# The first token's gate logits of batch 0 on TensorE instead of on one partition of VectorE

## The edit

Before, the three logits of the first token are made on one partition: a product of 1,536 elements and a sum over them. After, TensorE multiplies the first tile of `xs[0]`, 128 columns at a time, with a matrix that picks row 0, so that the first token comes to lie with its features on the partitions (in PSUM, repeated over 128 columns); VectorE copies this to SBUF as `x0T`; and four fp32 matmuls with 3 columns each sum up the logits. The constant `gwt` is loaded on 128 partitions instead of one. All rows of the result are alike; row 0 is used.

```diff
-R_STRENGTH, R_RATIO, R_EXP, R_RANK = 33, 39, 42, 45
+R_STRENGTH, R_TOKEN, R_LOGITS, R_RATIO, R_EXP, R_RANK = 33, 34, 39, 39, 42, 45
...
-        (gwt,), _ = region(a_end, [("gwt", [P, P, HT, E], F32)])
+        (gwt,), _ = region(a_end, [("gwt", [P, HT, E], F32)])
...
-            sp.dma_start(gwt[0:1],
-                         dram["gwr"][:, :, 0:E].rearrange("(o p) h e -> o p h e", o=1)).then_inc(s_rcd, 16)
+            sp.dma_start(gwt[:], dram["gwr"][:, :, 0:E]).then_inc(s_rcd, 16)
...
-            def first_logits(b):
-
-                x0 = xs[b][0:1, 0, :].rearrange("o (h p) -> o p h", p=P)
-                step(tt(prod[0:1], gwt[0:1], x0[:, :, :, None].to_broadcast([1, P, HT, E]), ALU.mult))
-                step(nc.vector.reduce_sum(rt0[0:1, 0:3], prod[0:1].rearrange("o p h e -> o e (p h)"), AX.X))
+            def first_token():
+
+                dve.wait_ge(s_x0, 1)
+                nc.vector.tensor_copy(flat(x0T), ps[:, ROUTE, :]).then_inc(s_x0r, 1)
...
-                step(tt(rt0[0:1, 3:6], rt0[0:1, 0:3], base0[0:1, 0, :], ALU.add))
+                dve.wait_ge(s_l0, 1)
+                step(tt(rt0[0:1, 3:6], ps[0:1, ROUTE, 16:16 + E], base0[0:1, 0, :], ALU.add))
...
-                        first_logits(0)
+                    if b and i == R_TOKEN + 1:
+                        first_token()
...
+            def first_token():
+
+                pe.wait_ge(s_lnout, 4 * LN["A1", 0] + 1)
+                for h in range(HT):
+                    last = mm(ps[:, ROUTE, tok(h)], xs[0][:, 0, tok(h)], row0[:], start=True, stop=True)
+                last.then_inc(s_x0, 1)
+
+            def first_logits():
+
+                pe.wait_ge(s_x0r, 1)
+                pe.wait_ge(s_rcd, 48)
+                for h in range(HT):
+                    last = mm(ps[:, ROUTE, 16:16 + E], x0T[:, h, :], gwt[:, h, :], start=h == 0, stop=h == HT - 1)
+                last.then_inc(s_l0, 1)
...
+                        if b and 6 * gg + u == R_TOKEN:
+                            first_token()
+                        if b and 6 * gg + u == R_LOGITS:
+                            first_logits()
                         if b and 6 * gg + u == R_RATIO:
                             ratio_sums(0, ROUTE)
```

More of the change, by code:

```diff
@@ L312, in post_ln_layers @@
         assert m_end <= p_end
-        (gwt,), _ = region(a_end, [("gwt", [P, P, HT, E], F32)])
-        (prod, gb, awt, asum, asum2, wsum, rat, base0, rt0, rk0, idx), m_end = region(p_end, [
-            ("prod", [P, P, HT, E], F32), ("gb", [P, 2, E], F32), ("awt", [P, 2, T], F32),
+        (gwt,), _ = region(a_end, [("gwt", [P, HT, E], F32)])
+        (x0T, gb, awt, asum, asum2, wsum, rat, base0, rt0, rk0, idx), m_end = region(p_end, [
+            ("x0T", [P, HT, P], F32), ("gb", [P, 2, E], F32), ("awt", [P, 2, T], F32),
             ("asum", [P, T], F32), ("asum2", [P, 2], F32), ("wsum", [P, 2, T], F32), ("rat", [P, 2], F32),
@@ L389, in post_ln_layers @@
         s_cos, s_xb, s_xb0 = sem("a1_x_cos"), sem("a1_residual_bias"), sem("a0_residual_bias")
+        s_x0, s_x0r, s_l0 = sem("m_first_token"), sem("m_first_token_read"), sem("m_token_logits")
         s_rcd, s_gwd, s_b2d = sem("m_route_const_dma"), sem("m_const_dma"), sem("m_bias_dma")
```

## The program it belongs to

```python
# h: (2, 512, 512), the output of the second attention layer after its layer norm
vision_len = int(s * 0.3)
text_strength = mean(abs(h[:, vision_len:, :]), axis=(1, 2))
vision_strength = mean(abs(h[:, :vision_len, :]), axis=(1, 2))
ratio = text_strength / (vision_strength + 1e-8)          # one number for each batch
gate_logits = concatenate([h, ratio], axis=-1) @ gate_w + gate_b      # gate_w: (513, 3)
gate_scores = softmax(gate_logits)
top_val, top_idx = top_k(gate_scores, 2)
for i in range(2):
    j = top_idx[:, 0, i]                                  # by the first token of each batch
    moe_out += top_val[..., i:i + 1] * expert_out[j, batch_idx]
```

## Baseline

| | before |
|---|---|
| median of 3 runs | 686.0 us (685.12 to 690.7) |
| the profiled execution | 682.36 us |
| its span in the profile | 680.7 us |
| TensorE busy | 619.0 us, 91% of the span |
| VectorE busy | 444.1 us, 65% |
| ScalarE busy | 344.2 us, 51% |
| GpSimd busy | 83.4 us, 12% |

### Its profile

The page is one execution under the profiler, slowest core; times in us unless marked ns, Lnnn a source line. Parts: engine busy times, 40 slices in busy tenths (PEclk is TensorE's granted clock), DMA queues, the critical chain, the costliest instruction groups (busy, mean ns, idle before and its releaser), DMA issues. The chain is left out here.

```text
span 680.7 us, 8696 instructions
## 1 busy us (share of the span) xinstructions
PE 619.0 (91%) x3256; PEld 463.8 (68%) x3256; DVE 444.1 (65%) x738; ACT 344.2 (51%) x579; POOL 83.4 (12%) x135
## 2 busy tenths in 40 slices
PE   4888999999999999999789899987898888998996
PEld 3666888888888888888545445874554457887774
DVE  3687644333474333468897875688887987857685
ACT  3655545333344333326436677082555845877870
POOL 2120000000000000031213343002232520000000
PEclk9999999999999999999899999998999999999999
DMA  7801322222222222200000030000000023014131
GB/s 258 296 1 60 126 93 93 92 92 92 92 94 93 93 92 92 62 1 0 1 3 3 2 136 22 1 2 0 5 1 3 4 62 109 32 60 142 64 108 62
DMA packets 14710, 45.06 MB, mean 66 GB/s; under 512 B 3144, under 2 KB 3656, under 8 KB 14160
## 3 DMA queue, kind: packets, MB, share of 16 engines
q1 hardware_dynamic: 14672, 44.57, 19.0%
HBM read 42.20 MB, written 2.10 MB: 65 GB/s over the span
## 5 line engine op out<-in xcount | busy, mean ns | idle before, releaser
L777 ACT ACTIVATE Pt<-ps 128x512 f32<-128x512 f32 (+1 forms) x176 | 85.7, 563 | 33.5 <-PE ps L1648 26.7
L1423 PE MATMUL ps<-XTh,fwh 128*128 128x512 f32 x224 | 88.3, 394 | 0.0
L1424 PE MATMUL ps<-XTh,fwl 128*128 128x512 f32 x224 | 88.3, 394 | 0.0
L1425 PE MATMUL ps<-XTl,fwh 128*128 128x512 f32 x224 | 88.3, 394 | 0.0
L1179 DVE TENSOR_REDUCE mtok<-ps 128x2 f32<-128x1024 f32 x64 | 68.1, 1085 | 22.6 <-PE ps L1600 21.5
L891 DVE TENSOR_TENSOR fwl<-raw,fwh 128x1536 fp32r<-128x1536 f32 x28 | 49.2, 1756 | 43.9 <-ACT fwh L599 43.5
L589 POOL TENSOR_SCALAR_AFFINE_SELECT Pt<-Pt 128x256 f32<-128x256 f32 (+1 forms) x96 | 50.0, 525 | 109.4 <-ACT Pt L777 108.9
L599 ACT ACTIVATE hhi<-hh 128x512 fp32r<-128x512 f32 x28 | 17.7, 633 | 82.2 <-DVE hh L1125 82.2
L1125 DVE TENSOR_TENSOR hh<-sg,ps 128x512 f32<-128x512 f32 x28 | 19.3, 688 | 60.2 <-PE ps L1425 60.1
L599 ACT ACTIVATE fwh<-raw 128x1536 fp32r<-128x1536 f32 x28 | 41.6, 1486 | 25.0 <-PE ps L1425 25.0
L1597 PE MATMUL ps<-Kop,Qop 128*128 128x384 f32 (+1 forms) x128 | 42.1, 412 | 10.5 <-DVE mtok L1179 6.1
(11 more groups left out here) (279 smaller groups left out, 1326.7 us busy)
## 6 DMA issues: line engine op xcount, KB each, us to landing
raw<-in_w_ffn SPq DMA_DIRECT2D x28, 768.0 KB, 4.3
raw<-in_w_moe SPq DMA_DIRECT2D x32, 256.0 KB, 2.9
raw<-in_w_qkv SPq DMA_DIRECT2D x5, 768.0 KB, 4.3
xT<-in_xT SPq DMA_DIRECT2D x2, 1024.0 KB, 8.9
xs<-in_x SPq DMA_DIRECT2D x2, 1024.0 KB, 10.0
raw<-in_w_o SPq DMA_DIRECT2D x4, 512.0 KB, 3.5
out<-xs SPq DMA_DIRECT2D x8, 256.0 KB, 2.4
bo<-in_bo SPq DMA_DIRECT2D x2, 256.0 KB, 6.2
```

The costliest lines, as they stand in the source:

```text
L777: nc.scalar.activation(Pt[gg % 2][:, UO[u] + a * w:UO[u] + (a + 1) * w], ps[:, EXP_BANK[n_u], 0:w], ACT.Exp, scale=SCALE1).then_inc(s_p, 1)
L1423: mm(out, lh, rh, start=first, stop=False)
L1424: mm(out, ll, rh, start=False, stop=False)
L1425: return mm(out, lh, rl, start=False, stop=last)
```

## Expected

The prediction took VectorE's queue to bound the end of batch 1's attention: -3.97 us removed plus 0.70 us copy gives -3.3 us, of which 3.0 reach the end, so 683.0 us, range 680.5 to 686.3 us.

## Measured

The kernel needs nearly the same time, 0.46% less.

| | before | after |
|---|---|---|
| median of 19 runs each | 686.1 us (682.68 to 691.99) | 683.99 us (679.37 to 686.47) |
| ratio of after to before | | 0.9954, 95% interval 0.9935 to 0.9973 |
| the profiled execution | 682.36 us | 682.74 us |
| its span | 680.7 us | 681.0 us |

The kernel became faster by 0.46% (1 - 0.9954), which is 3.2 us of 686.1 us, and by its interval between 1.9 and 4.5 us. The two spans show none of it: they differ by 0.3 us in the other direction. So the first thing to read is where the two traces part.

A forecast was written before the change was run, and what follows sets the result against it.

The forecast's parts named there:

- the copy: VectorE's added 128x512 copy out of PSUM: estimated at 0.70 us, ending near 539.4 us.
- within 1%: Whole kernel: the chance that its time changes by no more than 1% either way, put at 0.95.
- The forecast gain of 3.0 us: End of batch 1's attention: of 3.3 us saved there, 3.0 reach the kernel's end, as later stages hang on it.
- VectorE's queue bounds the stretch: End of batch 1's attention, 535 to 552 us: ScalarE stands still 5.29 us and TensorE 3.02 us for VectorE's transposes.
- the small matmuls: Added on TensorE: four fp32 matmuls of 128 columns and four of 3, estimated at some 2 us together.
- the ratio's matmul: On TensorE: its start moves from 538.56 to about 540.3 us, as the second four small matmuls wait for the copy.
- The exponentials that ScalarE runs before it waits for VectorE's transpose: On ScalarE, near the end of batch 1's attention: these should end near 543.5 us.
- ScalarE's release: The end of ScalarE's wait for VectorE's transpose, in batch 1's attention: expected near 544.4 us.
- the net of the queue: VectorE's work in the stretch: 3.97 us removed and 0.70 us added, a sum of -3.3 us.
- TensorE's and ScalarE's idle times hold the added matmuls: Same stretch: TensorE's idle 3.02 us and ScalarE's 5.29 us hold the small matmuls and the wait for the copy.
- the slow product with the values: On TensorE, after it stands still 3.02 us for VectorE's transpose out of PSUM: its next products run slowly.
- The way to a slower kernel: In-order wait for the copy drains ScalarE's exponentials, small matmuls take double: stretch grows 2 us, time 688 us.

## Looking back

### Why the prediction was right

The main cause of the measured gain is that VectorE's queue set the length of the stretch from its sum of absolute values to the transposes of the first batch's features, and the change takes 3.97 us (1.74 + 2.23 us) off it and puts 0.69 us on. Measured in two traces of each kernel, that stretch fell from 17.25 and 17.44 us to 14.47 us in both. With the product and the sum merely left out it fell to 13.71 us and the kernel took 682.85 us; with the same two instructions moved to a place where VectorE waits anyway the kernel took 682.81 us; and with them put back beside the new work it took 688.5 us. The kernel before, timed beside these three, took 687.52 us, so that with the two put back nothing of the gain was left. In that last kernel the stretch was 19.19 us: VectorE's queue held up not only its transpose but also the copy that TensorE waits for, and it was this wait that ended last.

Point by point:

- The forecast was 683.0 us, within 680.5 to 686.3 us, and "within 1%" at 0.95. Measured were 683.99 us, a ratio of 0.9954 (0.9935 to 0.9973). The forecast gain of 3.0 us stands against 3.2 us by the ratio and 2.1 us by the difference of the medians. That the size is so near is in part luck: the prediction had the gain of this stretch reach the end as it is, but counted from the start of VectorE's sum the end of the span came 1.67 us sooner in the first pair of traces and 4.24 us sooner in the second, and the low clock of TensorE lay on different work in each of these traces.
- That VectorE's queue bounds the stretch, with ScalarE and TensorE waiting for it: right. ScalarE's idle time ahead of its release fell from 5.29 to 0.51 us. That one partition's work costs a full instruction is plain in the page, too: the product of 1x1536 elements took 1.74 us, and a subtraction of 128x1536 elements takes 1,756 ns on average. The Trainium skill, in "VectorE: DVE Perf Modes", section "Why `tensor_reduce` can't reduce along partition axis", says that the engine streams along the free dimension and that each of the 128 partition lanes is a pipeline of its own; the trace agrees, by these two numbers.
- The terms: the copy was put at 0.70 us and took 0.69; the small matmuls were put at some 2 us and took 1.05 + 1.05 us; the copy was to end at 539.4 us and the ratio's matmul to start at about 540.3 us. With the 1.97 us by which this trace started late taken off, these were 539.39 and 540.36 us. The exponentials that ScalarE runs before it waits for VectorE's transpose were to end at 543.5 us and did at 543.65 us, ScalarE's release was to come at 544.4 us and came at 544.17 us, and VectorE's transpose came 3.36 us sooner, where the net of the queue was put at 3.3 us.
- That TensorE's and ScalarE's idle times hold the added matmuls: right but for 0.58 us. ScalarE, once released, waited another 0.51 us for scores that stood behind TensorE's product with the values. The prediction took 0.3 us off its 3.3 us without saying for what; the transposes lost 0.58 us of VectorE's 3.36 us, to this wait.
- The prediction named the slow product with the values together with TensorE's idle 3.02 us ahead of it. After the change that idle time is gone, and the product still took 3.32 us, at a granted clock of 0.70, where it takes 2.36 us at full clock; with the product and the sum on VectorE merely left out the idle time is gone too, and it took 2.36 us. So that idle time does not decide it. No term of the sum hung on it, and what does decide it stays open.
- The way to a slower kernel, a drained ScalarE behind TensorE's in-order wait, exists: with the product and the sum put back ahead of the copy, TensorE stood 4.71 us at that wait, its second four small matmuls took 1.87 us in place of 1.05 us, and ScalarE idled 6.60 us. In the change as it is the copy comes early enough, and the wait is 0.73 us.

Why the profiled spans (680.7 and 681.0 us) hide the gain: between 460 and 480 us, in code that the change does not touch, TensorE's granted clock was 0.91 in the first trace before and 0.66 in that after. A second trace of the kernel before had 0.66 there as well, and a span of 685.3 us.

### What to carry to other kernels

A sum over features of a single token, done on one partition, holds an in-order vector queue as long as the same instruction on 128 partitions (1.74 us for 1,536 elements on one partition, 1.76 us for 1,536 on each of 128). If other engines wait behind that queue, the place where it stands is worth most of its length (3.54 of 3.97 us in this stretch), and either fewer vector instructions there or a place where the queue idles brings it back (0.9917 left out, 0.9923 moved). When work goes to another engine instead, its wait for the intermediate copy stands in that engine's list ahead of everything behind it, so put the copy well ahead. For effects of a few microseconds compare stretches between two instructions that both kernels have, not spans.

### What the hardware showed that I had not expected

The low clock of TensorE is moved about rather than removed. Every one of the eight traces has a piece of it between 540 and 560 us, where the granted clock is 0.83 to 0.91 on average. The longest wait of TensorE in the 5 us ahead of the slow work is not the same: 3.02 us in the first trace before, 0.73 us after the change, 1.75 us with the product and the sum left out. In the first trace before, the low clock fell on the product with the values (3.80 us against 2.36 us), where ScalarE's stop hid it; after the change on the same product (3.32 us), half hidden; with the product and the sum left out, moved elsewhere, or with the second four matmuls one step later, it fell on the 16 transposes (3.46, 3.46 and 3.58 us against 1.97 us), where nothing hides it. So a kernel with less work reached the output projection later, counted from the start of VectorE's sum of absolute values: 19.38 us (558.38 - 539.00) with the two left out, 18.65 us (555.64 - 536.99) after the change. Over the transposes' 1.97 us the granted clock was 1.00, over their 3.46 us 0.55; the four matmuls of 3 columns took 1.05 us at 1.00 (2.4 GHz) and 1.87 us at 0.50 (1.2 GHz). The Trainium skill, in "TensorE: Matmul & The Clock Gate", section "What's actually happening", names these two states and says that activity lets the engine out of the slower one; it adds that where the change falls varies with the phase in which the work starts. The traces agree with the two states and with the variation: the kernel before ran the same transposes in 1.97 us in one execution and in 3.25 us in another, with the same waits of 0.75 and 1.20 us shortly before them. That the phase is the reason is not shown here.

Two earlier stretches of low clock, in attention code that is the same in all eight traces, came with starts of that same sum between 535.02 and 540.21 us. Between 460 and 480 us the granted clock was 0.91 in the first trace before and 0.66 to 0.71 in the other seven. Between 340 and 360 us it was 1.00 in three traces and 0.69 to 0.86 in five, and TensorE's transposes of the queries, between these two stretches, started at 453.69 to 454.04 us in the three and at 455.54 to 456.94 us in the five. The spread of 5.19 us (540.21 - 535.02) is more than the whole effect of the change.
